# Expert 0's columns from rows gathered ahead and one-hot products, in a gated attention and mixture-of-experts layer

## The chip, the cores and the metric

The kernel runs on one core of a Trainium2 chip. The metric is the device time of one execution in microseconds, the median of several runs. PE is the matrix engine (TensorE), DVE the VectorE, ACT the ScalarE, POOL the GpSimd engine, SP the engine that issues most transfers; each works through its own list of instructions in the order in which they are written, and they meet only at semaphores.

## The reference

```python
x = x + tanh(g_xattn) * xattn(layernorm(x), ctx)   # xattn: x and ctx rounded to fp8 in blocks of 128, then x @ ctx.T
x = x + tanh(g_ffn) * moe(layernorm(x))
# moe, S = 2048 rows of d = 512, E = 8 experts, top 2, capacity C = 640:
probs = softmax(xr @ Wg)
gate_vals, expert_idx = top_k(probs, 2)
# pos: place of a row in its expert's list, in the order of the rows; kept while pos < C
dispatched = xr[rows of the expert's list]           # (E, C, d)
h = relu(dispatched @ w1[e])                         # d_ff = 2048
out = sum over the two experts of gate * (h @ w2[e])
```

## The kernel before

The program has two parts. In the first, the prologue, four batches b of 512 rows (four tiles m of 128 rows each, 16 tiles in all) go through a chain: row statistics (`row_stats`), centring (`centre`), block maxima and scales (`row_scales`, for the context `context_top`, `context_most`, `context_scales`), scaling up (`up`, `context_up`), rounding to fp8 by adding and subtracting a large number (`round_rows`, `round_context`), scaling down (`down`, `context_down`), transposes (`turn_x`), the product with the context (`attend`), the residual and its statistics (`residual`, `norm_var`, `norm_scale`), the normalised rows (`normalise`), their split into a high and a low fp16 half (`halve`, `low_rows`), which is stored to memory as `x_split`, and the router's logits (`turn_norm`, `router`). `choose` takes the best two experts for tiles 0 to 7, 8 to 11 and 12 to 15; `place` and `first_places` count places; `first_onehots` writes for every tile a 128x640 fp16 matrix with a one where a row has a slot of expert 0; `find_rows` multiplies it with the row numbers, and `first_rows` turns the sums into indices. With these POOL gathers the 640 rows of expert 0 from `x_split` (`gather_x`), PE turns them (`turn_slots`), and ACT copies them as columns to `xT` (`first_columns`). The scales of the first weights come from the sum of their squares (`square` on ACT, `sums` on PE, `first_norm` and `first_scale` on DVE); `split_w1` and `low_w1` make the two fp16 halves of w1.

The second part runs over eight experts. PE forms hidden tiles f = 0 to 15 with 12 products of 512 columns each (L824), then the second layer (L754, with L733, L742 and L794 for the slots beyond 512). ACT and DVE split each hidden tile and w2 meanwhile, DVE takes the maxima of the next expert's weights, POOL scatters results and gathers the next rows and, in expert 0 only, writes the lists of the other experts (L485, 32 transfers).

Nothing reorders instructions: the lists of calls in each engine's block, written out by hand, are the order. A wait at the head of a list holds everything behind it on that engine. The first product of expert 0 (L824) waits for `xT_in` of slots 0 to 3, for the halves of w1 as it comes to them, and stands in PE's list behind `find_gates`. The lines that the prediction touches most are the rounding passes L1225 and L1229 (two inputs in SBUF), the residual L1247 (one input in PSUM), POOL's scalings L409 and L427, the one-hots L1363, `low_w1` L1327, `find_gates` L610 and the transposes L620.

## Time and profile before

| | us |
|---|---|
| median of 3 runs (lowest to highest) | 877.06 (876.99 to 879.04) |
| the profiled execution | 877.57 |
| its span, first to last instruction | 875.9 |
| first product of an expert (L824) starts | 168.0 |
| PE busy in the span | 806.2 |
| DVE busy in the span | 605.1 |
| ACT busy in the span | 366.4 |
| POOL busy in the span | 235.6 |

The span is the part that the trace sees; what lies around it belongs to the execution's own time. Busy shares are means over two very different parts, the prologue up to 168.0 us and the experts behind it, so each part has to be read by itself.

### The profile page before, as it was taken

How to read it: one execution, taken by the hardware profiler on the slowest of the kernel's cores; microseconds unless marked ns; L12 is line 12 of the kernel's file. 1: busy time of each engine (PE TensorE's matmuls, PEld its weight loads, DVE VectorE, ACT ScalarE, POOL GpSimd, SP SyncE). 2: the span in 40 equal slices, each digit the busy share in tenths (PEclk: the TensorE clock that was granted, in tenths of full speed). 3: DMA queues.
4: the chain of work that ended last, by engine and by line, in shares of the span. 5: the costliest groups of instructions: out<-in, count | busy, mean ns of one | idle time of the engine just before them, and what ended most of it. 6: DMA issues, size and time to landing. Idle time of an engine off the chain costs nothing.

```text
span 875.9 us, 12004 instructions
## 1 busy us (share of the span) xinstructions
PE 806.2 (92%) x4249; PEld 384.0 (44%) x4250; DVE 605.1 (69%) x958; ACT 366.4 (42%) x586; POOL 235.6 (27%) x208
## 2 busy tenths in 40 slices
PE   0288998699999999999999999999999999999996
PEld 0134557444444444444444444444444444444442
DVE  5999777876586786788677567756785678565430
ACT  4798968543214440434142414241434043414310
POOL 2241331776333032204300331033203320232010
PEclk9999996599999999999999999999999999999998
DMA  8600725584295269426732564376526653521000
GB/s 304 274 0 1 288 97 192 143 234 104 84 273 153 96 126 280 152 99 137 245 131 96 144 228 144 96 115 245 156 96 117 244 154 97 106 62 61 1 25 24
DMA packets 79257, 123.16 MB, mean 141 GB/s; under 512 B 43358, under 2 KB 43374, under 8 KB 75136
## 3 DMA queue, kind: packets, MB, share of 16 engines
q1 hardware_dynamic: 68032, 93.33, 34.6%
q0 software_dynamic: 10912, 29.50, 12.7%
q8 instruction: 15, 0.25, 0.1%
q14 instruction: 10, 0.08, 0.0%
q10 hardware_dynamic: 288, 0.00, 0.0%
HBM read 96.52 MB, written 18.95 MB: 132 GB/s over the span
## 4 chain that ended last, share of the span: by engine, by line
PE 81%; DVE 10%; ACT 3%; DMA 2%; issue 2%; POOL 1%; POOLq 0%; DVEq 0%; ACTq 0%
PE mm L824 38%; PE mm L754 36%; PE mm L541 2%; DVE region L1229 2%; PE mm L794 2%; DVE region L1225 2%; ACT region L882 1%; PE mm L733 1%; PE xT_ps L569 1%; DVE region L1199 1%; DMA region<-in_x 1%; PE mm L553 1%; DMA lists<-notes,goals 1%; DMA region<-x_split,row_next 1%; DVE region L1247 1%
## 5 line engine op out<-in xcount | busy, mean ns | idle before, releaser
L824 PE MATMUL mm<-region,w_split 128*128 128x512 f16 x1536 | 335.6, 381 | 1.7 <-ACT region L977 1.7
L754 PE MATMUL mm<-region 128*128 128x512 f16 x1536 | 335.8, 379 | 0.0
L824 PEld LDWEIGHTS mm<-region,w_split 128*128 128x128 f16 x1536 | 150.9, 98 | 185.1 <-issue 5.6
L754 PEld LDWEIGHTS mm<-region 128*128 128x128 f16 x1536 | 148.8, 98 | 181.3 <-issue 4.6
L1108 ACT ACTIVATE region<-mm 128x512 f16<-128x512 f32 x128 | 76.4, 597 | 310.2 <-PE mm L824 310.2
L1531 DVE SCALAR_TENSOR_TENSOR region<-mm,region 128x512 f16<-128x512 f32 x128 | 88.5, 691 | 103.8 <-ACT region L1108 103.8
L467 POOL DMA_INDIRECT out<-region,back_now x40 | 64.0, 1599 | 169.4 <-DVE region L1544 141.3
L1534 DVE SCALAR_TENSOR_TENSOR region<-w_stage,w_scale,region 128x512 f16<-128x512 f32 x128 | 96.1, 751 | 0.0
L1111 ACT ACTIVATE region<-w_stage,w_scale 128x512 f16<-128x512 f32 x128 | 91.2, 713 | 0.0
L1316 DVE TENSOR_REDUCE top<-w_stage 128x1 f32<-128x512 f32 x112 | 76.0, 678 | 1.5 <-DMA w_stage<-in_L_ffn_w 1.5
L1327 DVE SCALAR_TENSOR_TENSOR w_split<-w_stage,w_scale,w_split 128x2048 f16<-128x2048 f32 x32 | 73.7, 2348 | 1.7 <-DVE region L1560 1.7
L454 POOL DMA_INDIRECT region<-x_split,row_next x40 | 41.9, 1047 | 103.8 <-issue 89.7
L1544 DVE SCALAR_TENSOR_TENSOR region<-mm,gate_now,region 128x512 f32<-128x512 f32 x32 | 23.9, 748 | 64.8 <-PE mm L754 64.7
L1320 DVE TENSOR_REDUCE top<-w_stage 128x1 f32<-128x2048 f32 x28 | 62.6, 2276 | 0.0
L444 POOL PARTITION_ALL_REDUCE peak_all<-peak x14 | 5.1, 362 | 213.3 <-DVE peak L1296 213.3
L864 ACT ACTIVATE w_split<-w_stage,w_scale 128x2048 f16<-128x2048 f32 x32 | 61.6, 1991 | 0.3 <-PE mm L541 0.3
L1119 ACT ACTIVATE region<-mm 128x512 f16<-128x512 f32 x32 | 19.2, 599 | 99.7 <-PE mm L733 59.8
L1549 DVE SCALAR_TENSOR_TENSOR region<-mm,region 128x512 f16<-128x512 f32 x32 | 22.1, 691 | 48.0 <-ACT region L1119 48.0
L460 POOL DMA_INDIRECT region<-out,row_next x40 | 43.0, 1074 | 29.9 <-DMA out<-region,back_now 18.7
L882 ACT ACTIVATE region<-region 128x128 f32<-128x128 f32 x128 | 38.9, 392 | 9.5 <-DVE region L1229 5.7
L485 POOL DMA_INDIRECT lists<-notes,goals x32 | 32.1, 1003 | 13.9 <-issue 8.2
L1560 DVE SCALAR_TENSOR_TENSOR region<-mm,gate_rest,region 32x512 f32<-32x512 f32 x32 | 23.8, 745 | 1.1
(187 smaller groups left out, 561.0 us busy)
## 6 DMA issues: line engine op xcount, KB each, us to landing
w_stage<-in_L_ffn_w SPq DMA_DIRECT2D x64, 1024.0 KB, 6.2
region<-in_x SPq DMA_DIRECT2D x4, 1024.0 KB, 13.1
x_split<-region SPq DMA_DIRECT2D x8, 512.0 KB, 3.5
out<-region SPq DMA_DIRECT2D x4, 1024.0 KB, 6.1
w_stage<-in_ctx SPq DMA_DIRECT2D x2, 1024.0 KB, 11.5
region<-in_ctx SPq DMA_DIRECT2D x2, 1024.0 KB, 15.0
region<-x_split,row_next POOLq DMA_INDIRECT x40, 5.8
region<-out,row_next POOLq DMA_INDIRECT x40, 3.8
```

The source lines that it names most:

```text
L467: pool.indirect_dma_start(out_rows, bass.IndirectOffsetOnAxis(ap=back_now[:, s:s + 1], axis=0), acc[:, s, :], None, bounds_check=S - 1, oo ...
L754: mm = pe.matmul(mm2[s % 2][:, :], hidden[:, hh, f, s * P:(s + 1) * P], w2_split[:, wh, f, :], start=(f == 0 and hh + wh == 0), stop=(f == ...
L824: mm = pe.matmul(products(f), w1_split[:, wh, k, f * P:(f + 1) * P], xT[:, xh * KD + k, 0:WIDE], start=(k == 0 and wh + xh == 0), stop=(k ...
L864: nc.scalar.activation(w1_split[:, 0, k, :], w1_stage[:, k, :], ACT.Copy, scale=w_scale[:, 0:1]).then_inc(q["w1_hi"], 1)
L882: last = nc.scalar.activation(xq[b % 2][:, j * P:(j + 1) * P], xq[b % 2][:, j * P:(j + 1) * P], ACT.Copy, scale=scales[:, b, j:j + 1])
L1108: nc.scalar.activation(hidden[:, 0, f, 0:WIDE], products(f), ACT.Relu).then_inc(q["hidden_hi"], 1)
L1111: nc.scalar.activation(w2_split[:, 0, f, :], w2_stage[:, f, :], ACT.Copy, scale=w_scale[:, 1:2]).then_inc(q["w2_hi"], 1)
L1316: return V.tensor_reduce(top1[:, i:i + 1], part, X, ALU.max, apply_absolute_value=True)
L1320: return V.tensor_reduce(top2[:, k:k + 1], w2_stage[:, WF * k:WF * (k + 1), :].rearrange("p f d -> p (f d)"), X, ALU.max, apply_absolute_v ...
L1327: V.scalar_tensor_tensor(w1_split[:, 1, k, :], w1_stage[:, k, :], w_scale[:, 0:1], w1_split[:, 0, k, :], ALU.mult, ALU.subtract).then_inc( ...
L1531: V.scalar_tensor_tensor(hidden[:, 1, f, 0:WIDE], products(f), 0.0, hidden[:, 0, f, 0:WIDE], ALU.max, ALU.subtract).then_inc(q["hidden_don ...
L1534: V.scalar_tensor_tensor(w2_split[:, 1, f, :], w2_stage[:, f, :], w_scale[:, 1:2], w2_split[:, 0, f, :], ALU.mult, ALU.subtract).then_inc( ...
```

## The change

The change rewrites the order of the prologue on all four engines and how expert 0's columns are made. After tile 11 DVE takes the sums that `find_rows` has so far (`early_rows`), and POOL gathers those rows of expert 0 that lie in batches 0 to 2 (`gather_early`; `x_split` has a row of zeros in front, which slots without a row read). PE turns them into eight PSUM tiles of 128x512 (`early_columns`, one for each half and 128 features) and adds the rows of batch 3 to the same tiles as products of the split halves with the one-hots of tiles 12 to 15 (`late_rows`); ACT copies the eight tiles to `xT` (`late_columns`). Only the last 128 slots are still gathered as before. The sum of squares of the weights is made by PE too: `gram` multiplies each piece of 128 columns, read as bfloat16 at every second place, with itself, and DVE takes the diagonal. Scaling up and down of rows in batches 0, 1 and 3 moves in part from ACT to POOL, some context scalings from POOL and DVE to ACT, `low_rows(1)` from POOL to DVE, `low_w1(0, 0)` to an earlier place. In the expert loop the loads of w1's pieces wait for 1, 3 and 7 hidden tiles, and the indices for `x_split` are a second copy, one higher.

```diff
+W1_TILES = (0, 1, 3, 7)
...
+        gram_ps = marks_ps[:, P:2 * P]
+        sums_ps = marks_ps[:, 2 * P:2 * P + 1]
+        grams = [gram_ps, mm2[1][:, P:2 * P]]
+        sums_of = [sums_ps, mm2[1][:, 2 * P:2 * P + 1]]
+        early_slots = cut(64, 8, F16).rearrange("p (s c) -> p s c", s=FULL)
+        late_banks = [mm2[0], mm2[1], mm1[1][:, 0, :], mm1[1][:, 1, :], spare_ps, mm1[0][:, 1, :], mm2[0], mm2[1]]
+        late_order = [h * KD + k for k in range(KD) for h in range(2)]
+        on_diagonal = small[:, 7 * P:8 * P]
...
+            def load_w1_part(e, k, after):
+
+                sp.wait_ge(q["w1_lo"], after * KD + k + 1)
+                if W1_TILES[k] > 0:
+                    alone(sp, q["sp_passed"])
+                    sp.wait_ge(q["mm1_done"], after * NF + W1_TILES[k])
+                sp.dma_start(w1_stage[:, k, :], w1_t[e, :, k, :]).then_inc(w1_in[k], 16)
+
+            def load_w2_part(e, k, after):
+                sp.wait_ge(q["w2_lo"], after * NF + WF * (k + 1))
+                sp.dma_start(w2_stage[:, WF * k:WF * (k + 1), :],
+                             w2_t[e, :, WF * k:WF * (k + 1), :]).then_inc(w2_in[k], 16)
...
+                load_w1_part(e + 1, 0, e)
+                load_w1_part(e + 1, 1, e)
+                load_w1_part(e + 1, 2, e)
+                load_w2_part(e + 1, 0, e)
+                load_w1_part(e + 1, 3, e)
+                for k in range(1, KD):
+                    load_w2_part(e + 1, k, e)
...
+            def rows_up(b, h):
+                pool.wait_ge(q["x_up_ready"], b + 1)
                 half = xq[b % 2][:, 2 * h * D:(2 * h + 2) * D].rearrange("p (j n) -> p j n", n=P)
-                scales = x_deq[:, b, 2 * h * KD:(2 * h + 2) * KD].unsqueeze(2).broadcast_to([P, 2 * KD, P])
-                nc.gpsimd.tensor_tensor(half, half, scales, ALU.mult).then_inc(xq_ready[b], 2)
-
-            def low_rows(b):
-                pool.wait_ge(q["xn_hi"], 2 * b + 2)
-                nc.gpsimd.tensor_tensor(xn_split[:, :, 1, :], xn[:, :, :], xn_split[:, :, 0, :],
-                                        ALU.subtract).then_inc(split_ready[b], 2)
-
-            context_up(1)
-            context_down(0)
+                scales = x_up[:, b, 2 * h * KD:(2 * h + 2) * KD].unsqueeze(2).broadcast_to([P, 2 * KD, P])
+                nc.gpsimd.tensor_tensor(half, half, scales, ALU.mult).then_inc(x_upped[b], 1)
+
+            def rows_down(b, ms):
+                for m in ms:
+                    pool.wait_ge(q["x_rounded"], 2 * b + m // 2 + 1)
+                    tile = xq[b % 2][:, m * D:(m + 1) * D].rearrange("p (j n) -> p j n", n=P)
+                    scales = x_deq[:, b, m * KD:(m + 1) * KD].unsqueeze(2).broadcast_to([P, KD, P])
+                    nc.gpsimd.tensor_tensor(tile, tile, scales, ALU.mult).then_inc(xq_ready[b], 1)
+
+            def low_rows(b, h):
+                half = slice(2 * h, 2 * h + 2)
+                pool.wait_ge(q["xn_hi"], 2 * b + h + 1)
+                nc.gpsimd.tensor_tensor(xn_split[:, half, 1, :], xn[:, half, :], xn_split[:, half, 0, :],
+                                        ALU.subtract).then_inc(split_ready[b], 1)
+
...
+            rows_up(0, 0)
+            context_up(0)
+            rows_up(0, 1)
+            rows_down(0, range(MT))
+            rows_down(1, [0, 1])
             context_up(2)
-            context_down(1)
+            rows_down(1, [2, 3])
+            low_rows(0, 0)
             context_down(2)
-            context_up(3)
-            low_rows(0)
+            low_rows(0, 1)
+            rows_up(3, 0)
+            rows_up(3, 1)
             context_down(3)
-            low_rows(1)
-            low_rows(2)
+            low_rows(2, 0)
+            low_rows(2, 1)
...
+            def gather_early():
+                pool.wait_ge(q["no_row_in"], 16)
+                pool.wait_ge(q["prod_done"], NT)
+                pool.wait_ge(q["split_out"], 32 * (B - 1))
+                pool.wait_ge(q["early_ready"], 1)
+                alone(pool, q["pool_passed"])
+                for s in range(FULL):
+                    pool.indirect_dma_start(
+                        early_slots[:, s, :], None, xsplit[0:EARLY * P + 1, :],
+                        bass.IndirectOffsetOnAxis(ap=row_early[:, s:s + 1], axis=0)).then_inc(x_got[s], 16)
...
+            def gram(j, k):
+
+                pe.wait_ge((w1_in, w2_in)[j][k], 16)
+                if j == 1:
+                    pe.wait_ge(q["prod_read"], NT)
+                data = (w1_stage[:, k, :], w2_stage[:, WF * k:WF * (k + 1), :].rearrange("p f d -> p (f d)"))[j]
+                tops = data.bitcast(BF16).rearrange("p (c t) -> p c t", t=2)[:, :, 1]
+                for c in range(NF):
+                    piece = tops[:, c * P:(c + 1) * P]
+                    mm = pe.matmul(grams[j], piece, piece, start=(k == 0 and c == 0), stop=(k == KD - 1 and c == NF - 1),
+                                   skip_group_check=True)
+                mm.then_inc(q["grammed"], 1)
...
+            def early_columns(c):
+
+                for s in range(FULL):
+                    pe.wait_ge(x_got[s], 16)
+                if c == 0:
+                    pe.wait_ge(q["prod_read"], NT)
+                elif c == 1:
+                    pe.wait_ge(q["sums_read"], 2)
+                elif c < 4:
+                    pe.wait_ge(q["xnT_ready"], NT)
+                elif c == 4:
+                    pe.wait_ge(q["logits_read"], 2)
+                    pe.wait_ge(q["c_kept"], B)
+                elif c == 5:
+                    pe.wait_ge(q["logits_read"], len(GROUPS))
+                else:
+                    pe.wait_ge(xT_in[0], 16)
+                j = late_order[c]
+                for s in range(FULL):
+                    pe.matmul(late_banks[c][:, s * P:(s + 1) * P], early_slots[:, s, j * P:(j + 1) * P], ident16[:, :],
+                              start=(s == 0), stop=False, skip_group_check=True)
+
+            def late_rows(c, m0, m1):
+
+                pe.wait_ge(split_ready[B - 1], 2)
+                h, k = late_order[c] // KD, late_order[c] % KD
+                for m in range(m0, m1):
+                    pe.wait_ge(q["onehot_ready"], EARLY + m + 1)
+                    mm = pe.matmul(late_banks[c][:, :], xn_split[:, m, h, k * P:(k + 1) * P], first_onehot(EARLY + m)[:, 0:WIDE],
+                                   start=False, stop=(m == MT - 1), skip_group_check=True)
+                if m1 == MT:
+                    mm.then_inc(q["late_done"], 1)
...
-            def square(j, k):
-
-                act.wait_ge((w1_in, w2_in)[j][k], 16)
-                need(act, q["squared"], j * KD + k)
-                data = (w1_stage[:, k, :], w2_stage[:, WF * k:WF * (k + 1), :].rearrange("p f d -> p (f d)"))[j]
-                nc.scalar.activation(unread, data, ACT.Square, accum_out=squares[:, j, k:k + 1]).then_inc(q["squared"], 1)
...
+            def late_columns(c):
+                columns_wait(act, c)
+                nc.scalar.activation(xT[:, late_order[c], 0:WIDE], late_banks[c][:, :], ACT.Copy).then_inc(xT_in[c // 2], 8)
...
+                        act.wait_ge(q["rows_out"], 16 * B)
...
+            def row_max(b):
+                dve.wait_ge(q["centred"], b + 1)
+                prep.step(V.tensor_reduce(x_top, blocks(xq[b % 2]), X, ALU.max, apply_absolute_value=True))
...
+                dve.wait_ge(q["grammed"], (j + 1) * KD)
+                V.scalar_tensor_tensor(on_diagonal, grams[j], 1.0, ident32[:, :], ALU.mult, ALU.mult,
+                                       accum_out=squares[:, j:j + 1]).then_inc(q["squared"], 1)
...
+            def early_rows():
+
+                dve.wait_ge(q["found_done"], EARLY)
+                V.tensor_copy(row_early[:, :], found_ps[:, 0:FULL, 0]).then_inc(q["early_ready"], 1)
...
+                V.tensor_copy(row_split[:, :], found_ps[:, :, 0]).then_inc(q["idx_ready"], 1)
...
+            low_rows(1, 0)
             norm_scale(2)
-            residual(3, [1])
+            first_scale(0)
+            residual(3, [0, 1])
+            low_rows(1, 1)
+            choose(0)
+            low_w1(0, 0)
             residual(3, [2])
             norm_var(3)
+            residual(3, [3])
             norm_scale(3)
-            residual(3, [3])
+            first_places(0)
             norm_var(4)
+            first_onehots(0, 4)
+            choose(1)
             norm_scale(4)
-            choose(0)
-            choose(1)
-            first_places(0)
-            first_onehots(0, 6)
-            first_onehots(6, 8)
+            first_onehots(4, 5)
+            first_places(1)
+            first_onehots(5, 10)
             low_rows(3, 0)
+            first_onehots(10, 12)
             low_rows(3, 1)
-            first_places(1)
-            first_onehots(8, 12)
+            early_rows()
             choose(2)
             powers()
             first_places(2)
+            places()
             first_onehots(12, 16)
-            places()
-            first_rows()
-            list_loads()
+            first_norm(1)
+            first_scale(1)
             gates()
             notes_of_rows()
-            low_w1(0, 0)
             low_w1(0, 1)
             low_w1(0, 2)
             low_w1(0, 3)
-            first_norm(1)
-            first_scale(1)
+            first_rows()
+            list_loads()
```

PE, from the last `place` of the prologue to the first product of expert 0. Before (L600 `find_rows`, L610 `find_gates`, L620 `turn_slots`, L578 `sums`, L824 the product):

```order
L590 MATMUL mm1_0<-chosen16,ones16 128x8
L600 MATMUL marks_ps<-marks,region 128x1 x20
L610 MATMUL marks_ps<-marks,region 128x2 x80
L620 MATMUL xT_ps<-ident16,region 128x128 x8
L620 MATMUL mm2_0<-ident16,region 128x128 x8
L578 MATMUL mm1_1<-squares,ones32 128x4
...
L824 MATMUL mm1_0<-region,w1_split 128x512 x3
```

and now (L642 `gram`, L662 `place`, L676 `find_rows`, L649 `sums`, L709 `early_columns`, L718 `late_rows`, L686 `find_gates`, L922 the product):

```order
L642 MATMUL mm2_1<-w2_stage 128x128 x32
...
L662 MATMUL mm1_0<-chosen16,ones16 128x32
...
L642 MATMUL mm2_1<-w2_stage 128x128 x32
L676 MATMUL marks_ps<-marks,region 128x1 x5
L649 MATMUL mm2_1<-squares,ones32 128x1
L709 MATMUL mm2_0<-ident16,region 128x128 x4
L718 MATMUL mm2_0<-region 128x512 x4
...
L709 MATMUL mm1_1<-ident16,region 128x128 x8
...
L718 MATMUL mm1_1<-region 128x512 x8
...
L676 MATMUL marks_ps<-marks,region 128x1 x15
L686 MATMUL marks_ps<-marks,region 128x2 x80
...
L922 MATMUL mm1_0<-region,w1_split 128x512 x3
```

The transposes behind `find_gates` are gone; in front of it stand the grams of w2 and the eight column tiles.

DVE, from the last one-hots to the gates of expert 0. Before (L1363 one-hots, L1377 `places`, L1369 and L1371 `first_rows`, L1423 `list_loads`, L1391 `gates`, L1410 the end of `notes_of_rows`, L1327 `low_w1`, L1277 `first_norm`, L1289 `first_scale`, L1415 `first_gates`):

```order
L1363 TENSOR_SCALAR region<-slot_iota,slot_now 128x640 x3
L1377 SCALAR_TENSOR_TENSOR region<-mm1_0,region 128x128 [waits place_read]
...
L1369 TENSOR_SCALAR row_next<-marks_ps 128x5 [waits found_done,prep]
...
L1371 SCALAR_TENSOR_TENSOR back_next<-marks_ps,empty 128x5 [waits prep]
...
L1423 CAST loads<-mm1_0 128x8
L1391 TENSOR_REDUCE row_a<-region 128x16 [waits exp_out]
...
L1410 SCALAR_TENSOR_TENSOR goals<-code_of,unused 128x32 [waits prep]
L1327 SCALAR_TENSOR_TENSOR w1_split<-w1_stage,w_scale,w1_split 128x2048 [waits w1_hi] x3
L1327 SCALAR_TENSOR_TENSOR w1_split<-w1_stage,w_scale,w1_split 128x2048 [waits w1_hi,squared]
L1277 TENSOR_REDUCE norms<-mm1_1 128x1 [waits summed]
...
L1289 TENSOR_SCALAR w_scale<-w_scale 128x1 [waits prep]
L1415 COPY found<-marks_ps 128x5x2 [waits gates_found,scale2_ready]
```

and now (L1474 `places`, L1446 one-hots, L1353 `first_norm`, L1360 and L1367 `first_scale`, L1484 `gates`, L1503 notes, L1407 `low_w1`, L1461 and L1464 `first_rows`, L1508 `first_gates`):

```order
L1474 TENSOR_TENSOR codes<-codes,region 128x128 [waits prep]
...
L1446 TENSOR_SCALAR region<-slot_iota,slot_now 128x640 x3
L1353 SCALAR_TENSOR_TENSOR region,squares<-mm2_1,region 128x128 [waits grammed]
L1360 TENSOR_SCALAR unit<-mm2_1 128x1 [waits summed]
...
L1367 TENSOR_SCALAR w_scale<-w_scale 128x1 [waits prep]
L1484 TENSOR_REDUCE row_a<-region 128x16 [waits exp_out,scale2_ready]
...
L1503 SCALAR_TENSOR_TENSOR goals<-code_of,unused 128x32 [waits prep]
L1407 SCALAR_TENSOR_TENSOR w1_split<-w1_stage,w_scale,w1_split 128x2048 [waits w1_hi,x_rounded]
L1407 SCALAR_TENSOR_TENSOR w1_split<-w1_stage,w_scale,w1_split 128x2048 [waits w1_hi,c_rounded] x2
L1461 CAST row_split<-marks_ps 128x5 [waits found_done]
...
L1464 SCALAR_TENSOR_TENSOR back_next<-marks_ps,empty 128x5 [waits prep]
...
L1508 COPY found<-marks_ps 128x5x2 [waits gates_found]
```

`first_rows` moved from the front to behind three `low_w1`; `first_norm` and `first_scale` of w2 moved to the front, and with them the wait for `grammed`.

POOL, the scalings of the prologue. Before (L409 context, L427 `low_rows`, L454 the gather):

```order
L409 TENSOR_TENSOR w2_stage<-w2_stage,region 128x2048 [waits c_up_ready]
L409 TENSOR_TENSOR w2_stage<-w2_stage,region 128x2048 [waits c_rounded]
L409 TENSOR_TENSOR region<-region 128x2048 [waits c_up_ready]
...
L427 TENSOR_TENSOR region<-region 128x4x512 [waits xn_hi]
L409 TENSOR_TENSOR region<-region 128x2048 [waits c_rounded]
L427 TENSOR_TENSOR region<-region 128x4x512 [waits xn_hi] x2
...
L454 DMA region<-x_split,row_next 128x1024 [waits split_out,idx_ready]
```

and now (L457 `rows_up`, L443 context, L464 `rows_down`, L469 `low_rows` of half a batch, L501 `gather_early`):

```order
L457 TENSOR_TENSOR region<-region 128x1024 [waits x_up_ready]
L443 TENSOR_TENSOR w2_stage<-w2_stage,region 128x2048 [waits c_up_ready]
...
L464 TENSOR_TENSOR region<-region 128x512 [waits x_rounded] x6
L443 TENSOR_TENSOR region<-region 128x2048 [waits c_up_ready]
L464 TENSOR_TENSOR region<-region 128x512 [waits x_rounded] x2
L469 TENSOR_TENSOR region<-region 128x2x512 [waits xn_hi]
L443 TENSOR_TENSOR region<-region 128x2048 [waits c_rounded]
...
L457 TENSOR_TENSOR region<-region 128x1024 [waits x_up_ready] x2
...
L469 TENSOR_TENSOR region<-region 128x2x512 [waits xn_hi] x2
...
L501 DMA region<-x_split,row_early 128x1024 [waits early_ready,split_out,no_row_in,prod_done]
```

Rows of batches 0, 1 and 3 are scaled here now, and `low_rows` comes in halves, with a context scaling between the two of batch 0.

## Rows read from the trace of the kernel before

**Rows 1.** The page, shares of engines and granted clock in 40 slices.
```profile
PE 806.2 (92%) x4249; PEld 384.0 (44%) x4250; DVE 605.1 (69%) x958; ACT 366.4 (42%) x586; POOL 235.6 (27%) x208
...
PEclk9999996599999999999999999999999999999998
```

**Rows 2.** Waits of PE behind 168 us: total us, times, longest.
```profile
PE xT_ps L742 <- DVE region L1549: 1.9, 1, 1.9
PE mm L824 <- ACT region L977: 1.7, 1, 1.7
```

**Rows 3.** Window: length, busy PE, PEld, DVE, ACT, POOL, clock, DMA.
```profile
256.50:345.00 88.50, 88.50 (x417) 40.26 (x416) 63.29 (x91) 30.24 (x42) 20.80 (x19) 1.00 0.61 176
```

**Rows 4.** Timeline of PE: start us, us, engine line operation, [idle before].
```profile
114.09 7.11 PE L541 MATMUL mm<-region 128*128 128x512 f32 x16 [1.42 <-issue]
...
129.30 3.60 PE L541 MATMUL mm<-region 128*128 128x512 f32 x8
...
156.80 2.30 PE L610 MATMUL marks_ps<-marks,region 128*128 128x2 f16 x80 [2.74 <-DVE marks L1397]
...
163.12 1.01 PE L620 MATMUL xT_ps<-ident,region 128*128 128x128 f16 x8
...
168.00 44.39 PE L824 MATMUL mm<-region,w_split 128*128 128x512 f16 x192 [1.74 <-ACT region L977]
...
261.89 41.60 PE L824 MATMUL mm<-region,w_split 128*128 128x512 f16 x192
```

**Rows 5.** Timeline of DVE, columns as in the group above.
```profile
28.31 2.27 DVE L1217 TENSOR_TENSOR w_stage<-w_stage,region 128x2048 f32<-128x2048 f32 x1
...
104.04 0.75 DVE L1247 SCALAR_TENSOR_TENSOR region<-mm,tanhs,region 128x512 f32<-128x512 f32 x1 [2.71 <-PE mm L541]
...
108.00 2.29 DVE L1229 SCALAR_TENSOR_TENSOR region<-w_split,region 128x2048 f32<-128x2048 bf16 x1
...
112.13 2.93 DVE L1225 SCALAR_TENSOR_TENSOR region<-w_split,region 128x1024 f32<-128x1024 bf16 x1
115.10 4.97 DVE L1229 SCALAR_TENSOR_TENSOR region<-w_split,region 128x1024 f32<-128x1024 bf16 x1
...
145.56 2.35 DVE L1271 TENSOR_TENSOR region<-region 128x1024 f16<-128x1024 f32 x2
...
152.44 1.27 DVE L1363 TENSOR_SCALAR region<-slot_iota,slot_now 128x640 f16<-128x640 f16 x4
...
155.09 0.28 DVE L1391 TENSOR_REDUCE row_a<-region 128x16 f32<-128x128 f32 x1
...
159.49 0.19 DVE L1410 SCALAR_TENSOR_TENSOR goals<-code_of,unused 128x32 int32<-128x32 f32 x1
159.60 9.13 DVE L1327 SCALAR_TENSOR_TENSOR w_split<-w_stage,w_scale,w_split 128x2048 f16<-128x2048 f32 x4
```

**Rows 6.** Timeline of POOL.
```profile
110.37 3.61 POOL L409 TENSOR_TENSOR region<-region 128x2048 f32<-128x2048 f32 x1 [8.38 <-DVE region L1229]
114.56 4.42 POOL L427 TENSOR_TENSOR region<-region 128x2048 f16<-128x2048 f32 x1 [0.58 <-ACT region L964]
...
155.65 1.19 POOL L454 DMA_INDIRECT region<-x_split,row_next  x1 [14.04 <-DVE row_next L1369]
```

**Rows 7.** Two windows ahead of the first product.
```profile
7.50:153.70 146.20, 101.91 (x505) 62.83 (x505) 126.77 (x239) 120.20 (x244) 41.81 (x21) 0.95 0.44 166
13.00:66.00 53.00, 24.24 (x62) 12.05 (x62) 50.00 (x79) 43.54 (x98) 17.82 (x14) 1.00 0.46 177
```

**Rows 8.** Timeline of ACT, one square of a weight piece.
```profile
144.28 1.90 ACT L931 ACTIVATE w_split<-w_stage 128x2048 bf16<-128x2048 f32 x1
```

**Rows 9.** Windows of 1 us; the clock stands behind POOL.
```profile
136.00:137.00 1.00, 1.00 (x7) 1.00 (x7) 0.97 (x3) 1.00 (x3) 0.00 (x0) 0.55 0.80 291
...
146.00:147.00 1.00, 1.00 (x22) 1.00 (x22) 1.00 (x2) 0.91 (x3) 0.00 (x0) 0.68 0.00 0
...
173.00:174.00 1.00, 1.00 (x4) 0.40 (x3) 0.04 (x1) 0.67 (x2) 0.69 (x2) 0.67 1.03 365
```

505 lines of the change are left out of this document (242 added, 263 removed).

## The prediction

> **What bounds the kernel now.** I read the page first: PE is busy for 92% of the span, and its granted clock dips only in the seventh and eighth of the forty slices [rows 1]. Then the waits of PE: behind 168 us it idles twice, for 1.7 and 1.9 us, and the first of these ends at 168.00 itself [rows 2, 4]. A window as long as one expert shows 88.50 us of 88.50 busy at clock 1.00 [rows 3]. So from the first product of expert 0 to the end the kernel is a fixed stretch, 875.9 - 168.0 = 707.9 us, apart from two things: the 192 products of expert 0's first layer took 44.39 us against 41.60 for expert 1's [rows 4], 2.79 us more, because the granted clock was at its lower level, 1.2 GHz, until 173.7 us (a window at 0.67 is two thirds at one half) [rows 9]; and the wait of 1.9 us. Only the start of the first product and the clock that it finds can move the time.
>
> Ahead of 168 us I read DVE. Between 7.5 and 153.7 us, where the last one-hot is done (152.44 + 1.27), it is busy 126.77 of 146.20 us [rows 5, 7]. Where it works without a break a 53 us window shows 50.00 busy, 94%: small steps leave gaps [rows 7]. At 153.7 us DVE's list and the start of the products are 14.3 us apart.
>
> **Rounding beside POOL.** A rounding pass over half a batch, 128x1024, takes 1.2 us when POOL is still: a whole batch takes 2.29 [rows 5]. At 112.13 one takes 2.93: POOL's L409 ran until 113.98, and the pass ended 1.08 us later. The next, at 115.10, takes 4.97: POOL's L427 ran until 118.98, and it ended 1.09 us later [rows 5, 6]. So a pass with two inputs in SBUF stands still while POOL multiplies, and 5.5 us were lost there.  The Trainium skill (SBUF — State Buffer, Who interferes with whom) says that a DVE instruction with two SBUF inputs and a GpSimd instruction that reads SBUF exclude each other for the whole instruction; by that rule, the trace agrees, and the change, which brings more and shorter scalings to POOL, can lose such stretches anew.
>
> **The change, step by step, to the last one-hot (T, now 153.7).**
>
> *To the last scaled context.* `attend(3)` needs the context of batch 3 scaled down: `round_context(3)` ends at 108.00 + 2.29 = 110.29, POOL's L409 at 113.98, and PE's products start at 114.09 [rows 4 to 6]. In DVE's new list less stands ahead of this rounding: `context_up(0)` is POOL's (-2.27, rows 5), one residual tile fewer (-1.6: L1247 at 0.75 and, an estimate, as much for its statistics and the gap), `first_scale(0)` is behind it (-1.0: seven small steps of at most 0.19, as L1410), and the wait of 2.71 us for PE at 104.04 falls behind it [rows 5]. Against this, `context_down(2)` on POOL is released by `round_context(2)` just where DVE goes on with `round_rows(2, 1)`: one pass of it stands for POOL's 3.61 us [rows 6]. The rest of the waits I leave as they are. Net: -2.27 - 1.6 - 1.0 - 2.7 + 3.6 = -4.0. Bounds: -7.6 if the two don't meet; 0 if `rows_up(3)` on POOL and the half `low_rows` hold DVE's small two-input steps and a pass again, 1.8 to 2.2 us each (half of L409 or L427, rows 6).
>
> *To the last attend.* From 113.98 to the end of the last one, 132.90, are 18.9 us, though four tiles take 4 x 3.5 = 14.1 [rows 4]; transposes and logits of other tiles stand between. In the new list three groups of four transposes and waits for `down(3, ...)` stand between, which I put at 2.7: 16.8, so -2.1. Together -6.1, the last attend at about 126.8.
>
> *To T.* From 132.9 to 153.7 are 20.8 us, a chain through both PE and DVE. New in DVE's list there: `low_w1(0, 0)`, 9.13 / 4 = 2.28, `low_rows(1, 1)`, half of 2.35 = 1.2 [rows 5]. The grams of w2's first two pieces, 32 products, stand ahead of the last `place` while DVE makes its choice. Their price is not in the trace; the nearest row is eight 128x128 transposes in fp16 in 1.01 us at the lower clock [rows 4], 0.13 each, 4.0 for 32, of which the choice covers about 3; bounds 0 and 5.5 (twice the price, for operands read at every second place). With the one-hots of tiles 0 to 11 no longer in one row before the choice, -2.5. Sum 20.8 + 2.3 + 1.2 + 1.0 - 2.5 = 22.8, T = 126.8 + 22.8 = 149.6, which I take as 149.5.
>
> Two checks. DVE without any wait: 126.8 - 5.5 (held passes) - 2.3 + 2.35 + 2.3 = 123.6, over 0.94 is 131.4, T no earlier than 139, and 142.6 with the 3.6. And T = 153.7 if every gain is eaten.
>
> **From T to the first product, now 14.3.** Before: notes end at 159.68, then four `low_w1` until 168.73, and beside them five gathers, turns and copies, the last ending at 167.7. After: the columns of batches 0 to 2 no longer wait for T. The eight column tiles are 32 small products at 0.13 and 32 of 512 columns, which are 44.39 / 192 = 0.23 in the mean of expert 0, 0.217 at the upper clock, about twice that at the lower: 9 to 18 us from T, 12 if the clock rises 5.7 us on, as at 173.7 [rows 4, 9]. The early gather is issued some 7 us ahead of T; before, the third slot was being turned 7.5 us after the first issue (155.65 to 163.12) [rows 4, 6], so it costs about 1. Columns: T + 13. DVE's list is longer: diagonal 0.2, `sums` and back 0.5, `first_scale` 1.4, gates and notes 159.68 - 155.09 = 4.6, three `low_w1` 6.85, `first_rows` 0.45 [rows 5]: T + 14.0. Only then may PE run the 80 products of `find_gates`, 2.30 [rows 4], and enter the loop, 0.3: T + 16.6. In the kernel before these 80 lay under the gathers; this is the new wait that ends last. So the first product starts at 149.5 + 16.6 = 166.1, that is -1.9.
>
> **The clock.** Before, it fell at 136.1, 3.2 us after the last attend, among transposes and logits, and again at 146.4 [rows 9]. Now the dense column products end 3 to 5 us ahead of expert 0, and small products lie between. So it may be up, -2.8, or down, 0. I take half, -1.4. The Trainium skill (TensorE: Matmul & The Clock Gate, What's actually happening) describes the throttled state as the default that activity releases; by that rule, the trace agrees, since both falls follow thin work.
>
> **Costs taken as nothing.** Eight squares of 1.90 leave ACT [rows 8], which waits at the end anyway; eight column copies replace four. In the experts w1's later pieces are loaded after 1, 3 and 7 hidden tiles, while DVE's maxima reach them at tiles 4, 8 and 12; PE is busy without a break there [rows 3], and if a piece were late it would hold hidden tiles, about 2.6 us (12 products) each. A second copy of indices, 0.2, and ACT's wait for stored rows lie under the same cover. The 1.9 us before L742 [rows 2] stay: the lists' transfers are still released by expert 0's own products.
>
> Sum: 877.57 (span 875.9 and 1.67 around it) - 1.9 - 1.4 = 874.3. The median of the runs is 0.5 below that execution: 873.8. The steps above leave DVE's other waits as they were; T = 149.5 is still 7 us above the 142.6 of the first check, and I take 0.8 of that off for residuals and halves that no longer stand in one line with PE's attends. Forecast **873.0**, on the median's scale.
>
> **Rivals.**
> 1. *DVE nearly saturated.* The removed waits all go and the lock costs only its 3.6: T = 144 to 145, first product 161, -7, clock -1.4: 868.5. For it: DVE's idle before T is mostly waits on PE and ACT, and ACT loses 8 x 1.9 = 15 us of squares [rows 8]. Against it: 16 attends of 3.5 need 56 us of PE [rows 4], in one list with the rest. 0.22.
> 2. *The tail eats it.* T comes 1 to 3 us early but `find_gates` behind `first_rows` takes it back, and the clock is down: first product at 167 to 169, 876 to 878, no change that can be told. An early gather that lands later than T + 5 comes to the same. 0.24.
> 3. *The grams are dear, slower.* A gram product that reads every second place costs twice 0.13 at the lower clock or more. The 32 behind the last `place` end 4 to 8 us later, `first_norm` waits for them at the head of DVE's list, and gates, notes and `low_w1` wait behind it: first product 171.5, +3.5, with the clock down: 880.5. It decides from about 0.2 us a product. For it: no row shows such a read. Against: nothing shows a penalty either. 0.15.
>
> Forecast case 0.39, from 870 to 876. A measurement of this kernel tells about 0.3% from no change, 2.6 us: faster is below 874.4. From the cases: faster 0.22 + 0.34 = 0.56, same 0.24 + 0.03 = 0.27, slower 0.17 (rival 3 and a little of 2). The range that leaves out 2 in 10 reaches into rivals 1 and 3: 866.5 to 880; the forecast's own is 870 to 876.
>
> **What would show it.** The first L922 between 164 and 168; `round_context(3)` ending near 106; a rounding pass of about 4.8 us beside `context_down(2)`; the last one-hots ending near 149.5; 80 products of `find_gates` directly ahead of the first product; gram products at or below 0.13. I am wrong if expert windows behind the first are no longer 88.5, if `grammed` is waited for by over 2 us, or if PE waits for early slots past T + 5.

## The result, and the profile after

The changed kernel takes 886.28 us (median of 10 runs, 882.42 to 890.04) against 877.59 for the kernel before (10 runs, 875.49 to 879.06): a ratio of 1.0105, 95% interval 1.0082 to 1.0127. It is slower, where 873.0 was forecast, and it lies outside the range of 866.5 to 880.0.

The page of the profiled run (884.31 us, span 882.6), the rows that answer to [rows 1]: busy time of PE, and its granted clock in forty slices. Against the kernel before, the fourth slice (66 to 88 us) and the ninth (177 to 199 us) are at 8 instead of 9, and the eighth is at 8 instead of 5. The page says where the clock differs, not what it costs.

```profile
PE 824.8 (93%) x4409; PEld 400.7 (45%) x4410; DVE 607.0 (69%) x970; ACT 352.6 (40%) x574; POOL 234.8 (27%) x219
...
PEclk9998996889999999999999999999999999999998
```

The waits of PE behind 160 us (total, times, longest), which answer to [rows 2]. The first row is new: L922 is the first layer of an expert, L1629 is DVE's half of a hidden tile. The second is the wait for `first_rows` ahead of the 80 products of `find_gates`; the prediction had it, at 1 us (columns at T + 13, DVE at T + 14.0).

```profile
PE mm L922 <- DVE region L1629: 5.6, 1, 5.6
PE marks_ps L686 <- DVE back_next L1464: 3.3, 1, 3.3
PE xT_ps L840 <- DVE region L1647: 2.2, 1, 2.2
```

The timeline of PE around the start of expert 0, which answers to [rows 4]. The first product starts at 167.80, 0.2 us before the 168.00 of the kernel before; 36 products later (three hidden tiles) PE stands.

```profile
161.73 0.52 PE L676 MATMUL marks_ps<-marks,region 128*128 128x1 f16 x15
165.50 2.28 PE L686 MATMUL marks_ps<-marks,region 128*128 128x2 f16 x80 [3.25 <-DVE back_next L1464]
167.80 9.47 PE L922 MATMUL mm<-region,w_split 128*128 128x512 f16 x36
182.88 36.36 PE L922 MATMUL mm<-region,w_split 128*128 128x512 f16 x156 [5.61 <-DVE region L1629]
```

Who makes it stand is in the timelines of DVE and of SP's queue. DVE makes its half of a hidden tile (L1629), splits a piece of w2 (L1632) and takes the maximum of a slice of the next expert's w1 (L1394), always in this order. The maximum waits 7.42 us for the DMA of w1, and L1629 for the next tile stands behind it.

```profile
181.54 0.69 DVE L1394 TENSOR_REDUCE top<-w_stage 128x1 f32<-128x512 f32 x1 [7.42 <-DMA w_stage<-in_L_ffn_w]
182.14 0.68 DVE L1629 SCALAR_TENSOR_TENSOR region<-mm,region 128x512 f16<-128x512 f32 x1
```
```profile
170.15 1.33 SPq L399 DMA_TRANSPOSE region<-region  x1
171.86 5.90 SPq L391 DMA_DIRECT2D w_stage<-in_L_ffn_w  x3
```

The same places in the kernel before (its L1316 is the maximum; L373 and L329 are the transpose and the load): issued at 170.02 and landed at 176.80, and DVE waited 1.47 us where PE waited not at all.

```profile
176.80 0.69 DVE L1316 TENSOR_REDUCE top<-w_stage 128x1 f32<-128x512 f32 x1 [1.47 <-DMA w_stage<-in_L_ffn_w]
```
```profile
168.30 1.34 SPq L373 DMA_TRANSPOSE region<-region  x1
170.02 2.34 SPq L329 DMA_DIRECT2D w_stage<-in_L_ffn_w  x4
```

I take as landed the moment at which DVE's wait ends. So the piece is issued 1.84 us later and lands 4.74 us later: its own way is 9.7 us instead of 6.8. The issue is late because SP's list has the transpose of the last 128 slots ahead of it, which waits for their gather. Before, this was the fifth of five gathers, issued at 163.07; now it stands behind `first_rows`, which stands behind three `low_w1`, and is issued at 166.27:

```profile
166.27 0.95 POOL L512 DMA_INDIRECT region<-x_split,row_split  x1 [18.12 <-DVE back_next L1464]
```

The sum against the span before, 875.9: first product -0.2; the 192 products of expert 0 without the stall 51.44 - 5.61 = 45.83 against 44.39, +1.4; the stall +5.6; together +6.8, and measured 882.6 - 875.9 = +6.7. The +1.4 is two things. At the start the clock is back up 3.1 us after the first product (5.7 before), about -1.3. And it falls once more at 181.6, while PE stands, and stays at its lower level until 188, about +2.6 (5.1 us of products at half the rate). Windows of 3 us (length, busy PE, PEld, DVE, ACT, POOL, clock, DMA share, GB/s):

```profile
178.00:181.00 3.00, 0.00 (x0) 0.00 (x0) 0.00 (x0) 0.51 (x1) 2.39 (x3) 1.00 1.08 435
181.00:184.00 3.00, 1.12 (x3) 0.44 (x4) 2.46 (x5) 0.00 (x0) 2.39 (x3) 0.53 1.07 293
184.00:187.00 3.00, 3.00 (x8) 1.06 (x7) 1.96 (x4) 0.00 (x0) 1.32 (x2) 0.50 0.88 206
187.00:190.00 3.00, 3.00 (x13) 1.27 (x12) 1.18 (x2) 1.21 (x2) 0.98 (x1) 0.83 0.06 20
```

An expert further on is what it was [rows 3]:

```profile
264.00:352.50 88.50, 88.50 (x418) 40.17 (x416) 63.24 (x93) 30.24 (x42) 20.32 (x19) 1.00 0.54 154
```

This profiled run lies 2 us below the median. What the others have more is looked for in a second profile below.

### The profile page after: what moved, and what is told of

It reads as the page before. It is cut to its first block, busy times and chain, and to the rows that moved or that the text cites. A ratio compares the mean times of both kernels' runs of the same rounds, so it can differ in the third digit from the quotient of the medians.

```text
span 882.6 us, 12413 instructions
## 1 busy us (share of the span) xinstructions
PE 824.8 (93%) x4409; PEld 400.7 (45%) x4410; DVE 607.0 (69%) x970; ACT 352.6 (40%) x574; POOL 234.8 (27%) x219
## 4 chain that ended last, share of the span: by engine, by line
PE 81%; DVE 8%; DMA 4%; issue 2%; SPq 2%; ACT 1%; POOL 1%; POOLq 0%; DVEq 0%; ACTq 0%
PE mm L922 37%; PE mm L852 36%; DMA w_stage<-in_L_ffn_w 3%; PE mm L602 2%; PE mm L892 2%; DVE region L1305 1%; DVE region L1301 1%; PE mm L831 1%; SPq L337 1%; PE mm L629 1%; SPq L336 1%; ACT region L979 1%; DMA lists<-notes,goals 1%; DVE bn L1327 1%; DVE region L1323 1%
## 5 line engine op out<-in xcount | busy, mean ns | idle before, releaser
L922 PE MATMUL mm<-region,w_split 128*128 128x512 f16 x1536 | 337.0, 382 | 5.6 <-DVE region L1629 5.6
L922 PEld LDWEIGHTS mm<-region,w_split 128*128 128x128 f16 x1536 | 151.1, 99 | 190.0 <-DVE region L1629 6.1
L1629 DVE SCALAR_TENSOR_TENSOR region<-mm,region 128x512 f16<-128x512 f32 x128 | 88.5, 691 | 107.1 <-ACT region L1174 107.1
L1632 DVE SCALAR_TENSOR_TENSOR region<-w_stage,w_scale,region 128x512 f16<-128x512 f32 x128 | 96.2, 752 | 0.0
L1394 DVE TENSOR_REDUCE top<-w_stage 128x1 f32<-128x512 f32 x112 | 76.0, 678 | 7.4 <-DMA w_stage<-in_L_ffn_w 7.4
L1407 DVE SCALAR_TENSOR_TENSOR w_split<-w_stage,w_scale,w_split 128x2048 f16<-128x2048 f32 x32 | 73.8, 2348 | 1.8 <-DVE region L1658 1.7
L512 POOL DMA_INDIRECT region<-x_split,row_split x36 | 34.7, 963 | 107.2 <-issue 89.1
L1191 ACT ACTIVATE region<-xT_ps 128x512 f16<-128x512 f16 x16 | 8.7, 594 | 30.4 <-PE xT_ps L840 28.0
```

The lines of the kernel that those rows point to most:

```text
L922: mm = pe.matmul(products(f), w1_split[:, wh, k, f * P:(f + 1) * P], xT[:, xh * KD + k, 0:WIDE], start=(k == 0 and wh + xh == 0), stop=(k ...
L1394: return V.tensor_reduce(top1[:, i:i + 1], part, X, ALU.max, apply_absolute_value=True)
L1407: V.scalar_tensor_tensor(w1_split[:, 1, k, :], w1_stage[:, k, :], w_scale[:, 0:1], w1_split[:, 0, k, :], ALU.mult, ALU.subtract).then_inc( ...
L1629: V.scalar_tensor_tensor(hidden[:, 1, f, 0:WIDE], products(f), 0.0, hidden[:, 0, f, 0:WIDE], ALU.max, ALU.subtract).then_inc(q["hidden_don ...
L1632: V.scalar_tensor_tensor(w2_split[:, 1, f, :], w2_stage[:, f, :], w_scale[:, 1:2], w2_split[:, 0, f, :], ALU.mult, ALU.subtract).then_inc( ...
```

## The experiments

Theory A: expert 1's first piece of w1 is late because SP issues it behind the last slots' gather and transpose. Rival B: the new waits for hidden tiles ahead of the pieces (`W1_TILES`) make it late. Rival C: it is late because other transfers share the way with it. All edits are to the changed kernel unless said otherwise.

**The tile waits taken out.**

```diff
-W1_TILES = (0, 1, 3, 7)
+W1_TILES = (0, 0, 0, 0)
```

> The changed kernel with only the waits for hidden tiles ahead of w1's pieces taken out of SP's list; the waits for w1_lo and the last slots' transpose stay where they are. In the changed kernel PE stood for 5.6 us (177.3 to 182.9) behind a DVE maximum that waited for the first piece of expert 1's w1, issued at 171.9. Theory A (the piece is late because SP issues it behind the last slots' gather and transpose): no change, issue near 171.9, stall 5 to 6.5 us, time 886 +- 2. Rival B (the tile waits make the pieces late): stall gone, second low clock gone, time 878. Rival C (the piece is late because other transfers share the queues): pieces 1 to 3 now join it, so it lands later than the 9.7 us it took, stall 6.5 to 9, time 887 to 890.

Measured: 887.49 us (4 runs, 884.7 to 891.3). First product 167.92, issue 172.49, landing 181.42, stall 5.32 us: as theory A has it. B is out, since neither issue nor stall moved by more than 0.7 us.

**Three pieces ahead.**

```diff
+            for k in (0, 1, 2):
+                sp.wait_ge(q["w1_lo"], k + 1)
+                sp.dma_start(w1_stage[:, k, :], w1_t[1, :, k, :]).then_inc(w1_in[k], 16)
             sp.wait_ge(x_got[FULL], 16)
             sp.dma_start_transpose(xT[:, :, FULL * P:NS * P], x_slots[:, FULL, :]).then_inc(xT_in[FULL], 16)
...
```

In the first turn of the loop these three pieces are left out.

> The changed kernel with the first three w1 pieces of expert 1 issued by SP ahead of its wait for the last slots' gather, each behind its own w1_lo alone (so near 161 to 163, against 171.9); everything else as it was. Theory A: DVE's maximum no longer waits, the stall of 5.6 us and the second stretch at the lower clock (2.5 us) go, the first product stays at 167.8 (+-0.5): time 878 +- 2. Rival C (contention): the pieces take longer than 9.7 us beside the gathers, or they delay the last slots' gather, its transpose or the gathered acc rows; a stall of 2 to 5 us stays somewhere in expert 0, time 881 to 886. If the second clock drop has a cause of its own (not the stall), the stall goes but 2.5 us stay: 880.5.

Measured: 881.48 us (10 runs, 877.95 to 884.26), ratio 1.0042 (1.0022 to 1.0062). PE runs all 192 products without a break, and neither stall nor second fall of the clock is there:

```profile
171.71 43.90 PE L930 MATMUL mm<-region,w_split 128*128 128x512 f16 x192
```

So the stall comes from the place of the pieces in SP's list, and the second fall comes with the stall. By the ratios (1.0105 and 1.0042) this one move gives back about 5.5 of 9.2 us. But the median came 3.5 us above the 878 expected, and the row shows where: the first product starts at 171.71, not at 167.8. Everything from about 112 us on is late in this profile, ahead of anything that the edit touches.

**The found rows ahead of the low parts.**

```diff
             notes_of_rows()
+            first_rows()
+            list_loads()
             low_w1(0, 1)
             low_w1(0, 2)
             low_w1(0, 3)
-            first_rows()
-            list_loads()
```

> The changed kernel with one move in DVE's list: the found rows and the loads (three or four small steps) stand directly behind the notes, ahead of the three low parts of w1, instead of behind them. Theory A: the last slots' gather is issued when the columns are done (about 162.5 against 166.3), the transpose near 166.5, expert 1's first w1 piece near 168 (against 171.9); stall 5.6 - 3.9 = 1.7 or less, 80 find_gates products under the low parts, first product 165.5 (against 167.8). Time 886.3 - 2.3 - 3.9 = 880, and 877.5 if the second low-clock stretch (2.5) goes with the stall. Rival C (the piece is late by contention with gathered acc rows and notes): the landing stays about 10 us behind the issue and the stall shrinks by less, 3 to 5 us remain, time 882 to 884. Rival D (find_gates ahead of the products is not what holds the start): first product stays within 0.5 of 167.8.

Measured: 886.20 us (6 runs, 881.55 to 890.43): no gain. DVE now waits itself: PE finds the rows of the last three tiles only behind all columns (L676, the row at 161.73 above), so `first_rows` had nothing to read for 6.4 us and held the low parts. The wait in the profile of this version (who waited for whom, total, times, longest):

```profile
DVE row_split L1461 <- PE marks_ps L676: 6.4, 1, 6.4
```

The stall is 4.9 us. The profiled run is the slowest of the six. I had moved one end of a chain and not looked at the other.

**The loss made in the kernel before.** One wait in its SP list:

```diff
+            sp.wait_ge(q["mm1_done"], 1)
+            alone(sp, q["sp_passed"])
             with nc.sync.Fori(0, E - 1) as e:
                 load_w1(e + 1, e * KD)
```

> The kernel before, with one wait added in SP's list: the w1 pieces of expert 1 are issued only behind expert 0's first hidden tile (about 172 to 173.2 against 170.0 to 170.2), so 2 to 3 us later; nothing else changed. In the kernel before DVE waited 1.5 us for this piece and PE not at all; in the changed one 7.4 and 5.6, so DVE can take about 1.8. Theory A: DVE waits 1.5 + 3 = 4.5, a new PE stall of about 2.7 us ahead of one of the first hidden tiles, and with it a new stretch at the lower clock if a stall of this length brings one (0 or 2.5): time 877.6 + 2.7 = 880.3, up to 882.8. Rivals B and C (tile waits, contention of the changed kernel's own transfers): nothing of either is here, the time stays within 1 us of 877.6.

Measured: 884.34 us (4 runs, 882.80 to 884.73), ratio 1.0078 (1.0057 to 1.0098). Nothing of the change is in this kernel, and it has the same stall:

```profile
167.76 10.45 PE L826 MATMUL mm<-region,w_split 128*128 128x512 f16 x36 [1.74 <-ACT region L979]
183.28 35.42 PE L826 MATMUL mm<-region,w_split 128*128 128x512 f16 x156 [5.08 <-DVE region L1533]
```

The first layer of expert 0 takes 50.94 us from its first to its last product, against 44.39: +6.6 us, of which 5.1 are the stall and 1.5 the clock, and the median is 6.6 above that of the kernel before. The issue moved by 3.44 us (173.46) and the landing by 5.14 (181.94). So the stall is 5.1, not the 2.7 that was expected (3.1 with this issue and a constant way of 6.8 us): the way itself grew to 8.5. DVE waited 6.9. In four profiles the difference of the two waits is the same: 6.9 - 5.1, 7.4 - 5.6, 5.3 - 3.5 (the second profile below), 3.28 - 1.47 (the held rows below): 1.8 us. That is what DVE can wait before PE stands, and the kernel before had used 1.47 of it. Its margin was 0.3 us.

**The gathered rows held back.** POOL's acc rows, and the notes behind them, wait until the piece has landed:

```diff
             pool.wait_ge(q["rows_out"], 16 * B)
+            pool.wait_ge(w1_in[0], 32)
             gather_acc()
```

> The changed kernel with POOL's gathered acc rows and the notes behind them held until the first w1 piece of expert 1 has landed; nothing else changed. In the changed kernel this piece took 9.7 us from issue to landing, 6.8 in the kernel before. Rival C (the acc rows and notes share the queues with it and make it late): it lands 6.8 to 7.5 us after its issue, the stall falls from 5.6 to about 3, time 886.3 - 2.7 = 883.6. Theory A with no part for contention: landing 9 to 10 us behind the issue, stall as before, 886.3 +- 1. A third outcome: the lists of the later experts come late and PE's 2.2 us wait at the end of expert 0 grows by what the notes lose, about 6: 888 to 892.

Measured: 887.32 us (4 runs, 884.76 to 887.99). The piece is issued at 172.09 and lands at 177.82, after 5.7 us instead of 9.7; the stall is 1.47:

```profile
172.09 6.10 SPq L391 DMA_DIRECT2D w_stage<-in_L_ffn_w  x3
```
```profile
177.82 0.69 DVE L1395 TENSOR_REDUCE top<-w_stage 128x1 f32<-128x512 f32 x1 [3.28 <-DMA w_stage<-in_L_ffn_w]
```

So C is no rival of A but a second cause. The piece lands 4.74 us later than in the kernel before: 1.84 are its later issue, 2.9 its longer way, and without POOL's transfers beside it the way is 4.0 us shorter. The edit holds the acc rows and the lists alike; which of the two the piece waits for is not separated. What the edit gave is paid back at the end of expert 0, where the lists are late by what the notes lost, the third outcome of the expectation (the time is just below its 888 to 892):

```profile
PE xT_ps L841 <- DVE region L1648: 6.2, 1, 6.2
...
PE mm L923 <- DVE region L1630: 1.5, 1, 1.5
```

How the transfers stand in each other's way is in windows of 172 to 176 us (the last two columns are the DMA share and GB/s), of the changed kernel, of the kernel before, and of this version. With acc rows and lists in flight a share of 1.20 moves 164 GB/s. Before, with four pieces of w1 issued within 2.3 us, 0.97 moves 373; the windows differ in the pieces too, so they put no price on the contention:

```profile
172.00:176.00 4.00, 4.00 (x20) 1.79 (x19) 1.36 (x2) 2.41 (x4) 3.08 (x4) 1.00 1.20 164
```
```profile
172.00:176.00 4.00, 4.00 (x17) 1.61 (x15) 1.36 (x2) 1.21 (x2) 3.08 (x4) 0.79 0.97 373
```
```profile
172.00:176.00 4.00, 4.00 (x20) 1.78 (x19) 1.36 (x2) 2.07 (x4) 0.00 (x0) 1.00 0.93 257
```

**The changed kernel again,** for the part of the loss that the first profile doesn't have.

> The changed kernel once more, unchanged, for a second profile. Its runs spread from 882.4 to 890.0 and the first profile (884.3) lies below their median. Theory A2 (the spread is the granted clock in the stretches where PE does thin work, and moves the first product): a run of 886 to 890 shows the clock at its lower level also near 50 to 57 or 112 to 118 us, as the profiles of two experiments do, and its first product 2 to 5 us later than 167.8; stall and landing as before (5 to 6.5). Rival (the spread is the landing time of expert 1's pieces): the first product stays at 167.8 +- 0.5 and the stall is longer by the difference.

Measured: 886.33 us, the median itself; span 884.7. The timeline of PE in this second profile of the same kernel: four tiles of attention that took 7.10 us at 111.94 take 9.28, and the first product starts 4.45 us later than in the first profile. The stall is 3.45 us, below the 5 to 6.5 expected: the way of the piece is 8.5 us.

```profile
114.33 9.28 PE L602 MATMUL mm<-region 128*128 128x512 f32 x16
...
172.25 10.21 PE L922 MATMUL mm<-region,w_split 128*128 128x512 f16 x36
185.91 35.53 PE L922 MATMUL mm<-region,w_split 128*128 128x512 f16 x156 [3.45 <-DVE region L1629]
```

The sum of this run against before: first product +4.25; 192 products without the stall 49.19 - 3.45 = 45.74, +1.35; stall +3.45; together +9.05, measured +8.8. In this run, at the median, half of the loss is the start, half the stall with its clock. The windows of 1 us show the fall at 112:

```profile
111.00:112.00 1.00, 0.96 (x11) 0.90 (x9) 0.86 (x3) 0.86 (x3) 1.00 (x1) 1.00 0.00 0
112.00:113.00 1.00, 1.00 (x6) 1.00 (x7) 1.00 (x5) 0.90 (x4) 0.48 (x1) 0.51 0.00 0
```

The fall at 112 is not the only one. In the kernel before the granted clock is 1.00 in every window of 2 us from 30 to 136 us. In the changed kernel it is down from 83 to 93 us already in the first profile (changed kernel, then before):

```profile
84.00:86.00 2.00, 2.00 (x12) 2.00 (x10) 2.00 (x1) 1.03 (x2) 2.00 (x1) 0.50 1.05 401
```
```profile
84.00:86.00 2.00, 1.95 (x10) 1.07 (x8) 1.93 (x3) 1.96 (x5) 0.00 (x0) 1.00 0.03 8
```

In the second profile it is down also from 51 to 57 us. And of the 4.45 us about 1.5 are there by 107 us, ahead of the fall at 112. So the question is which fall counts. That the spread of the runs goes with the clock is in their mean granted clocks: in the 12 runs of the version with the row search moved (below) the four fastest, 871.2 to 873.3 us, have 0.980 or 0.981, the other eight, 876.3 to 882.9 us, 0.970 to 0.977.

**The second rounding pass moved away from POOL's scaling** (in DVE's list `round_rows(2, 1)` stands behind `first_norm(0)`, `residual(1, [2, 3])` and `row_max(3)`).

> The changed kernel with one move in DVE's list: the second rounding of batch 2's rows stands behind a diagonal, two residual tiles and the row maxima of batch 3, so that it no longer meets POOL's scaling of the context (4.51 us for a pass that takes 1.22 alone). Theory L (that pass holds DVE, and DVE sets the pace up to the last attend): the pass takes 1.2 to 1.3, round_context(3) and the last attend 3.3 us earlier, time 883.0. Rival (PE's thin work at the lower clock or POOL's own chain sets the pace): T moves by less than 1 us, 886 +- 1.5. Rival 2 (batch 2's rows now come late to their transposes, attend(2) starts later): 887 to 889.

Measured: 886.94 us (4 runs, 883.10 to 888.79): nothing gained. The pass does what the theory says (1.23 us against 4.51 beside POOL), the path doesn't. The Trainium skill (SBUF — State Buffer, Who interferes with whom) says that the two exclude each other; by that rule, the trace agrees: in the changed kernel the pass ends 1.1 us behind POOL's scaling, and away from it it takes 1.23. Still its 3.3 us bought nothing. The pass and POOL in the changed kernel, then the pass moved:

```profile
82.73 4.51 DVE L1305 SCALAR_TENSOR_TENSOR region<-w_split,region 128x1024 f32<-128x1024 bf16 x1
```
```profile
81.64 4.52 POOL L443 TENSOR_TENSOR region<-region 128x2048 f32<-128x2048 f32 x1 [5.06 <-DVE region L1305]
```
```profile
88.91 1.23 DVE L1305 SCALAR_TENSOR_TENSOR region<-w_split,region 128x1024 f32<-128x1024 bf16 x1
```

It ends at 90.14 instead of 87.24, since it now stands behind other work; `attend(2)`, which needs these rows turned, starts at 93.59 instead of 90.69.

**One low part in DVE's wait** (with the three pieces ahead).

```diff
             early_rows()
+            low_w1(0, 1)
             choose(2)
...
             notes_of_rows()
-            low_w1(0, 1)
```

> The version with three w1 pieces of expert 1 issued ahead, and one more move in DVE's list: the second low part of w1 stands ahead of the choice for the last tiles, where DVE waited 3.5 us for their logits. Theory (the way from the last one-hot to the first product is DVE's list): first product 2.3 us earlier against T, time 881.5 - 2.3 = 879.2. Rival (PE at its lower clock sets T and the low part only pushes the last choice later): if the logits come earlier than the low part ends, T moves by up to +1 and the gain is 1.3: 880.2. Rival 2 (columns and copies are the end): no gain, 881.5.

Measured: 876.76 us (12 runs, 871.65 to 880.81), ratio 0.9997 (0.9978 to 1.0015). From the end of the last one-hots to the first product are 13.8 us (157.90 to 171.71), 16.0 in the version before it and in the changed kernel: the 2.2 of the theory. The rest of the 4.7 by which the median fell (3.9 by the ratios) is not explained by this edit.

**The row search ahead of the columns,** `first_rows` ahead of the gates, `find_gates` between the columns.

```diff
             sums(1)
+            find_rows(13, 16)
             early_columns(0)
...
             late_rows(5, 0, MT)
+            find_gates()
             early_columns(6)
...
-            find_rows(13, 16)
-            find_gates()
```

> The last version, and the row search moved: PE finds the rows of tiles 13 to 15 ahead of the columns instead of behind them, DVE keeps the found rows ahead of the gates, and PE's 80 find_gates products stand between the sixth and the seventh column. Theory (with the early pieces the start is set by DVE's list and then find_gates behind it): the 80 products (2.3) no longer stand between the last low part and the first product, which starts about 162.5 to 165 in a profile like the first one (167.8); time 879.2 - 2.3 = 876.9, and 875.5 if the clock is up at the start because dense columns stand directly ahead. Rival (the gates come late): PE waits for the marks ahead of column 6, up to 2 us, gain 0.5: 878.7.

Measured: 876.79 us (12 runs, 871.20 to 882.86), ratio 0.9987 (0.9962 to 1.0011). In the profile the way from the last one-hots is 12.8 us and the clock is up at the first product (192 products in 41.61 us), but the median did not follow: 876.79 against 876.76.

**Needless products in PE's waits:** 52 of 128 columns near 49 us, then also 24 near 79 and 36 near 86 us, on top of the last version. Their results are read by nobody.

> The version with early pieces, low part in the wait and moved row search (median 876.8; its profile had the lower clock from about 51 to 57, 85 to 95 and 112 to 119 us, first product 170.55), with 52 needless products of 128 columns (0.057 us each, 3.0 in all; their results are read by nobody) in the 3.7 us in which PE waits near 49 to 52 us. Theory A2 (granted clock in the prologue sets the spread and costs up to 4 us to the first product): the clock stays up from 50 to 57, the two tiles behind it take 3.6 us instead of 5.5, the fast runs (870 to 872) become the rule: median 873 to 875. Rival 1 (only the later stretches count, DVE has slack near 55 us): the clock stays up there and the median stays at 876.8 +- 0.8. Rival 2 (the needless products delay the next transpose or end behind the wait): 877.5 to 879.

> The version before this with needless products in two more places where PE waits: 24 (1.4 us) near 79 us and 36 (2.1 us) near 86 us. Theory A2: the clock is up also in most of 82 to 95, the tiles behind 91 us start with full clock (14.1 instead of 15.8 for eight), first product 2 to 3 us earlier than without: median 871 to 873. Rival 1 (what follows is set by DVE and POOL: the context of batch 3 comes at 112 anyway): the clock is up, the first product moves by less than 1 us against the version with the first filling only. Rival 2 (the fillings push transposes and logits back): 877 to 880.

Measured: 876.68 (12 runs, 872.17 to 880.51) and 877.35 (12 runs, 873.64 to 879.75). The clock stays up where the products are, as expected; no time comes of it. In the first it falls again at 67 and 84, in the second at 90, in both at about 111. So mending the falls near 50 and 85 us alone gives nothing.

**Needless products in the thin stretch ahead of 112 us:** 24 of 128 columns between transposes and logits, on top of the version with the row search moved.

```diff
             turn_norm(1, [1, 2])
             router(1, [0, 1])
+            filler(24, 1, 12)
```

> The version with early pieces, low part in the wait and moved row search (median 876.8), with 24 needless products of 128 columns (1.4 us at the upper clock) in the middle of the transposes and logits that PE runs from 107 to 114 us. In ten profiles so far of the changed kernel and its versions the clock stayed up at 112 us in three (four tiles of attention in 7.1 us, columns from 153.3 to 153.7) and fell there in seven or more (8.8 to 9.4 us, columns from 157.5). Theory A3 (that fall, and not the ones near 50 and 85 us, is what costs 4 us before the first product): if the needless products keep the clock up at 112, the four tiles take 7.1 us, the columns start at 155 or earlier, first product 167 to 168 against 170.5, median 873 to 874. Rival 1 (they delay the transposes by 1.4 us and the clock falls all the same): the median rises to 878. Rival 2 (clock up at 112, but DVE or POOL sets the pace behind it): four tiles in 7.1 us and no change of the median, 876.8 +- 0.8.

Measured: 874.13 us (12 runs, 873.18 to 877.35), ratio to the kernel before 0.9970 (0.9957 to 0.9983). The clock is up from 109 to 136 us, the four tiles take 7.03 us, and this version beats both kernels. Against the version without these products (876.79, ratio 0.9987, 0.9962 to 1.0011) the median is 2.7 us lower, but the two intervals overlap, and three of the twelve runs without them are faster than the fastest with them (873.18). What changed plainly is the spread: 4 us against 12.

```profile
110.92 1.54 PE L664 MATMUL mm<-w_stage 128*128 128x128 bf16 x24
115.31 7.03 PE L610 MATMUL mm<-region 128*128 128x512 f32 x16
...
168.55 41.61 PE L944 MATMUL mm<-region,w_split 128*128 128x512 f16 x192 [1.06 <-ACT region L1089]
```

Against the kernel before, the gain is not an earlier start: the first product is at 168.55, 0.5 us later than at 168.00. It is the clock, which is up when the products begin (41.61 us for the 192 against 44.39).

All profiles of the changed kernel and its versions, in the order in which their last one-hots end. The clock is that of the window from 112 to 116 us, and the start is that of the four tiles. The expectation of the last experiment speaks of ten profiles; they were eleven, three with the clock up and eight with the fall.

| version | clock | start | four tiles, us | last one-hots end | first product |
|---|---|---|---|---|---|
| changed kernel, first profile | 1.00 | 111.94 | 7.10 | 151.76 | 167.80 |
| tile waits out | 1.00 | 112.10 | 7.04 | 151.84 | 167.92 |
| gathered rows held | 1.00 | 112.31 | 7.03 | 152.05 | 168.14 |
| filled ahead of 112 | 1.00 | 115.31 | 7.03 | 155.21 | 168.55 |
| three pieces ahead | 0.50 | 113.82 | 9.28 | 155.67 | 171.71 |
| filled near 49 | 0.50 | 114.06 | 9.19 | 155.97 | 169.21 |
| changed kernel, second profile | 0.50 | 114.33 | 9.28 | 156.21 | 172.25 |
| filled at three places | 0.50 | 113.92 | 8.81 | 157.37 | 171.53 |
| row search moved | 0.51 | 114.34 | 9.32 | 157.73 | 170.55 |
| low part in the wait | 0.55 | 114.52 | 9.39 | 157.90 | 171.71 |
| found rows ahead | 0.57 | 114.67 | 9.38 | 158.07 | 173.78 |
| rounding pass moved | 0.74 | 116.61 | 9.08 | 158.18 | 174.25 |

Two things move the last one-hots. From the start of the four tiles to there it is 39.7 to 39.9 us in the four profiles with the clock up, the filled one among them, and 41.6 to 43.5 in the eight with the fall: so in the profiles the fall at 112 goes with 1.7 to 3.8 us. And the start itself lies at 111.9 to 112.3 in the first three and at 113.8 to 114.7 in seven others. In the filled version it is at 115.3, 1.5 us of it the filling, so all that this version's one-hots come later than at 152 is there before the tiles begin. That the fall costs time rests on these twelve profiles. The last experiment is one profile with the clock up, as three of eleven were without it, and a median that fell as forecast but not clear of noise against its own base. Open are what shifts the start, and why the clock of the changed kernel holds in some runs and not in others.

## Why the prediction was wrong

Against the prediction's own sum, the second profile, at the median, is 6.1 us late at the first product (172.25 for 166.1) and 6.0 us too long behind it (712.4 for 707.9 - 1.4). So two steps failed. Half of the miss is the cost of the moved loads, put at nothing; in the other half the largest part, about 2.7 us, is the fall of the clock at 112, for which the sum has no term.

Step by step, first profile / second profile where they differ.

- *To the last scaled context, -4.0:* `round_context(3)` ends at 108.15 / 108.78, against 110.29: -2.1 / -1.5. The attend behind it starts at 111.94 / 114.33, against 114.09. The 4.8 us pass beside `context_down(2)` came as predicted (4.51), but two-input steps were held too, as `L1228` at 97.04 for 1.59 us beside POOL's `rows_up(3)`, which the bounds had named and the sum had not.
- *The last attend at 126.8:* 127.8 / 131.9. The first is 1 us off because two misses partly cancel: the start is 2 us late, and the tiles take 15.8 us instead of 16.8. In the second the step failed: of the 4.2 us more, about 1.5 are there by 107 us, and the rest is the fall of the clock at 112. The prediction has no term for either; in the kernel before the clock is up until 136 us.
- *T = 149.5:* 151.8 / 156.2. From the last attend it is 24.0 / 24.3 us instead of 22.8; DVE waits 3.5 us for the last logits there. The gram products cost 3.57 us for 32, 0.11 each at the lower clock, where 0.13 was assumed, and rival 3 is out.
- *T to the first product, 16.6:* 16.0 in both. The columns took 10.2 instead of 13, DVE's list 13.7 instead of 14.0, `find_gates` 2.28 directly ahead of the products. DVE's list held to 0.3 us. The columns were 3 us quicker, as the clock was up under them, which changed nothing, since DVE's list ended last.
- *First product 166.1 (-1.9):* 167.8 (-0.2) / 172.3 (+4.3). In the first profile the gain is eaten as rival 2 has it; in the middling run it is a loss, for a reason that no rival named.
- *The clock at the start, -1.4:* -1.3 / -0.6. The size in the first profile is luck. The term was half of a choice between up and down, and neither came: the clock was up through the columns, fell at 164.5 while PE waited for `first_rows`, and was back 3.1 us after the first product (4.6 in the second profile, 5.7 before).

```profile
164.00:165.00 1.00, 0.00 (x0) 0.00 (x0) 1.00 (x4) 0.00 (x0) 0.00 (x0) 0.55 0.00 0
```

- *Costs taken as nothing:* this is the step that failed, in every profile of the changed kernel. "PE is busy without a break there [rows 3], and if a piece were late it would hold hidden tiles": the prediction priced the lateness of the later pieces, by the tiles' waits in front of them, and did not follow the first piece's place in SP's queue. It put `first_rows` behind three `low_w1`; the last slots' gather stands behind `first_rows` on POOL and was issued 3.2 us later than before, and expert 1's first piece stands behind that gather in SP's list. PE stood 5.6 / 3.5 us for it, and the clock fell again. And it is not only the issue: what lies in flight beside it changes how long it takes, 5.7 to 9.7 us for the same piece.
- *The fixed stretch of 707.9 us behind the first product:* 882.6 - 167.8 = 714.8, and 712.4 in the second profile. It was fixed only as long as DVE's wait for the piece stayed below 1.8 us. The row with 1.47 us was in the profile before; the prediction looked at the waits of PE alone, and PE did not wait.

Of the six signs that should show it, three came (the pass, the 80 products directly ahead, the grams), and the first product between 164 and 168 came in the first profile only; `round_context(3)` and T were 2 us late. None of the three signs of being wrong came: the expert windows stayed at 88.5, nothing waited for `grammed`, and PE waited for early slots for 0.6 us. No sign was placed where the loss is.

## What to carry to other kernels

Take as fixed behind a point only what has no queue of its own reaching across that point: for each list that issues transfers, ask what the moved wait stands in front of, up to the next iteration's loads. A wait of an engine that doesn't set the pace has used up part of its slack; measure how much is left (here 1.47 of 1.8 us were used) before calling a stretch fixed. And where a kernel's time spreads from run to run, one profile is one draw: here the first had the first product 0.2 us early, the second 4.3 us late.

## What the runs showed of the hardware

- The same 128x2048 piece of w1 took 5.7 us from issue to landing with POOL's gathered acc rows and lists held back, and 6.8, 8.1, 8.5, 8.5, 8.9 and 9.7 us beside or just behind them (kernel before, found rows ahead, kernel before with late pieces, second profile, tile waits out, first profile). A window with such transfers shows a DMA share of 1.20 at 164 GB/s, one with mostly pieces of w1 0.97 at 373.
- In the second profile the granted clock fell from 2.4 to 1.2 GHz at 112 us, behind 5 us of transposes and logits in which PE was busy for 0.96 to 1.00 of each microsecond; in the one profile with 24 needless products of 128 columns (1.54 us) in the same stretch it stayed up. The Trainium skill (TensorE: Matmul & The Clock Gate, What's actually happening) describes the throttled state as the default that activity releases; by that rule, the clock kept up by more products agrees, but a fall while the profile shows PE busy does not follow from it, and no run here shows why it came.
- The same kernel kept that clock in one profile and lost it in the next, and the first product moved by 4.45 us with it (167.80 and 172.25); about 1.5 us of this were there already at 107 us.
- A rounding pass with two inputs in SBUF took 4.51 us beside POOL's scaling and 1.23 us away from it, and the 3.3 us bought nothing, since other work stood ahead of it instead.
